# Smaller first node set (5, 7, 7, 6 blocks), and the second set's kept results fetched after the last scatters

## What was changed

The sets have 5, 7, 7 and 6 blocks in place of 7, 6, 6 and 6 (19 blocks still belong to the fixed visits). The pairs, the chunks' linear steps, the scatters and the fills are placed anew in the visits. The kept results of the first set are fetched between the two scatters of the last set, those of the second set behind all scatters; `combine` of the second set moves behind the first dynamic expert. The buffers of sums and kept results are placed anew.

```diff
-CHUNK_BLOCKS = ((4, 3), (4, 2), (4, 2), (4, 2))
+CHUNK_BLOCKS = ((3, 2), (4, 3), (4, 3), (4, 2))
...
-    PAIRS_AT = (3, 2, 3, 2, 2, 2, 1, 1, 2, 2, 2, 2, 2, 1, 1, 1, 1, 2, 1, 2, 1, 0, 0, 0)
+    PAIRS_AT = (3, 3, 2, 2, 2, 2, 1, 2, 2, 2, 1, 2, 2, 2, 1, 2, 2, 2, 2, 2, 1, 0, 0, 0)
...
-    LINEAR_AT = {v: CHUNKS[L0 + n] for n, v in enumerate((3, 5, 10, 12, 19, 21))}
+    LINEAR_AT = {v: CHUNKS[L0 + n] for n, v in enumerate((3, 6, 11, 14, 19, 21))}
     RANK_AT = {v + 1: c for v, c in LINEAR_AT.items()}
...
-    SEND_AT = [2 * (COMPLETE[0] + pairs_beside(CHUNKS[0]) + 2), 2 * (U0 + 1)]
-    SEND_AT += [min(2 * HEAD_U[v] + n, NG) for v, n in zip(RANK_AT, (8, 5, 8, 4, NG, NG))]
+    SEND_AT = [2 * U0, 2 * U0 + 3]
+    SEND_AT += [min(2 * HEAD_U[v] + n, NG) for v, n in zip(RANK_AT, (4, 2, 4, 2, NG, NG))]
...
-    FILL_AT = ([1 + e for e in range(X)], [9 + e // 2 for e in range(X)])
+    FILL_AT = ([1 + e for e in range(X)], [8 + e // 2 for e in range(X)])
...
-    COMBINE_AT = {AHEAD - 1: 6, AHEAD: 12}
+    COMBINE_AT = {AHEAD - 1: 6, AHEAD: 4}
...
                 if v == AHEAD - 1:
                     sp.wait_ge(s_hi2, STEPS * LOADS[AHEAD] + 1)
+                    sp.wait_ge(ch.lin, NB)
                     load_sums(SETS[1])
-                    sp.wait_ge(ch.lin, NB)
                     load_sums(SETS[2])
...
             for c, a, z in zip(CHUNKS, [RAW] + SEND_AT, SEND_AT):
                 gather_groups(a, z)
-                if c is SETS[STILL].chunks[0]:
+                if c is SETS[STILL].chunks[1]:
                     pool.wait_ge(s_none, 16 * STILL)
                     gather_kept(SETS[0])
-                    gather_kept(SETS[1])
                 send(c)
...
+            gather_kept(SETS[1])
             gather_kept(SETS[2])
...
             dve.wait_ge(s_combined[0], 2 * FIRST)
-            dve.wait_ge(s_combined[1], 2 * (RINGT * TH // 2 - FIRST))
```

More of the change, by code:

```diff
@@ L180, in gnn_moe_layer @@
     HALF, FIRST, SECOND = CHUNKS[0].z, SETS[0].z, SETS[1].z
-    assert STILL == 3 and L0 == 2 and 2 * SECOND + HALF <= NR * GT and (SECOND - FIRST) * D <= NR * GT * WIN
-    assert FIRST - HALF < CM
-    assert 3 * (BLOCKS - SECOND) * D <= KD * NA and RINGT * TH <= 2 * SECOND
-    COMBINE_AT = {AHEAD - 1: 6, AHEAD: 12}
-    assert sum(COMBINE_AT.values()) >= 2 * FIRST + 2 * 2 * -(-(RINGT * TH // 2 - FIRST) // 2)
+    THIRD = SETS[1].chunks[1].a
+    assert STILL == 3 and L0 == 2 and HALF <= CM and (FIRST - HALF + THIRD - FIRST) * D <= NR * GT * WIN
+    assert 2 * FIRST <= RINGT * TH and RINGT * TH + 2 * (SECOND - FIRST) <= NR * GT
+    assert (3 * (BLOCKS - SECOND) + SECOND - THIRD) * D <= KD * NA
+    COMBINE_AT = {AHEAD - 1: 6, AHEAD: 4}
+    assert sum(COMBINE_AT.values()) == 2 * FIRST
     SWEEP = [range(X) if k % 2 == 0 else range(X - 1, -1, -1) for k in range(len(SETS))]
@@ L418, in sums_at, with kept_place @@
             if z <= HALF:
-                return G[0:P, 2 * SECOND + a:2 * SECOND + z, :]
+                return xr[0:P, 0, a:z, :]
             if z <= FIRST:
-                return xr[0:P, 0, a - HALF:z - HALF, :]
+                return s_places[0:P, THIRD - FIRST + a - HALF:THIRD - FIRST + z - HALF, :]
+            if z <= THIRD:
+                return s_places[0:P, a - FIRST:z - FIRST, :]
             if z <= SECOND:
-                return s_places[0:P, a - FIRST:z - FIRST, :]
+                spare = 3 * (BLOCKS - SECOND)
+                return acc_places[0:P, spare + a - THIRD:spare + z - THIRD, :]
             return acc_places[0:P, a - SECOND:z - SECOND, :]
+        def kept_place(b, j):
+            return 2 * b + j if b < FIRST else RINGT * TH + 2 * (b - FIRST) + j
         def kept_at(b, j):
             if b < SECOND:
-                return G[:, 2 * b + j, :]
+                return G[:, kept_place(b, j), :]
             return acc_places[:, BLOCKS - SECOND + 2 * (b - SECOND) + j, :]
@@ L682, in gather_kept @@
                         if b < SECOND:
-                            pool.wait_ge(main.used, NG * GT + 2 * b + j + 1)
+                            pool.wait_ge(main.used, NG * GT + kept_place(b, j) + 1)
                         pool.indirect_dma_start(kept_at(b, j), None, r_d[s.index], bass.IndirectOffsetOnAxis(
```

## What the kernel has to compute

```python
def layer(x):
    x = x + gnn(layernorm(x)) 
    return x + ffn(layernorm(x))

def gnn(x, edge_src, edge_dst, edge_weight, weight, bias):
    support = x @ weight
    msgs = support[edge_src] * edge_weight[:, None]
    return segment_sum(msgs, edge_dst, num_segments=3125) + bias

def ffn(xf):                                # 8 experts, 256 -> 1024 -> 256
    top_w, top_i = top_k(xf @ Wg + bg, 2)
    top_w = softmax(top_w)
    w_dense = sum(one_hot(top_i, 8) * top_w[..., None], axis=1)
    out = 0
    for e in range(8):
        h = gelu(xf @ W1[e] + b1[e])
        out = out + w_dense[:, e:e + 1] * (h @ W2[e] + b2[e])
    return out
```

## Where the time went without the edit

| what | before |
|---|---|
| median of 3 runs | 838.7 us (837.53 to 841.73) |
| profiled execution, its own time | 838.46 us |
| its span | 836.4 us |
| TensorE matmul busy (PE) | 708.7 us (85%) |
| VectorE busy (DVE) | 508.1 us (61%) |
| ScalarE busy (ACT) | 364.7 us (44%) |
| GpSimd busy (POOL) | 574.5 us (69%) |

### One profiled run, no edit

How to read it: one execution, slowest core, us unless ns; L and a number is a source line. 1 busy time by engine, 2 the same in 40 slices (tenths; PEclk the granted TensorE clock), 3 DMA queues, 4 the chain that set the end, 5 groups by cost and what they waited for, 6 DMA issues and landing times.

```text
span 836.4 us, 15564 instructions
## 1 busy us (share of the span) xinstructions
PE 708.7 (85%) x5265; PEld 696.8 (83%) x5265; DVE 508.1 (61%) x1457; ACT 364.7 (44%) x662; POOL 574.5 (69%) x555
## 2 busy tenths in 40 slices
PE   0069999972997998977999999999999887899990
PEld 0069998862997998977999999999999887899990
DVE  5677633433344585774347878544677798857770
ACT  4735001110343353543244735535547564477760
POOL 5677777776777777777777777777778836153252
PEclk9999999985897998988999998999999998999995
DMA  9999974993788668975889798877776875847832
GB/s 236 336 308 297 294 188 141 277 270 116 218 260 247 191 192 259 284 215 158 244 238 285 225 273 292 253 203 241 248 242 218 264 215 153 259 112 223 232 73 25
DMA packets 114704, 188.36 MB, mean 225 GB/s; under 512 B 14458, under 2 KB 86589, under 8 KB 114496
## 3 DMA queue, kind: packets, MB, share of 16 engines
q0 software_dynamic: 27168, 69.05, 28.7%
q1 hardware_dynamic: 54796, 67.31, 27.9%
q10 hardware_dynamic: 32660, 50.99, 19.9%
HBM read 134.28 MB, written 53.01 MB: 224 GB/s over the span
## 4 chain that ended last, share of the span: by engine, by line
PE 53%; DMA 14%; DVE 11%; issue 10%; POOL 6%; POOLq 2%; ACT 2%; DVEq 1%; SPq 0%; ACTq 0%
PE ps_agg L931 21%; PE ps_o L1078 13%; PE ps_h L1063 12%; DMA result<-osw,add_i 6%; DMA G<-xn_d,src_t 5%; POOL G L655 2%; PE ps_m L990 2%; DMA x_sb<-in_x 2%; POOL y_d L669 2%; PE ps_y L1049 1%; PE ps_g L999 1%; PE ps_y L990 1%; DVE w_lo L1368 1%; DVE raw_bn L1214 1%; DVE h_lo L1601 1%
## 5 line engine op out<-in xcount | busy, mean ns | idle before, releaser
L655 POOL DMA_INDIRECT G<-xn_d,src_t x392 | 407.7, 1040 | 121.4 <-issue 89.4
L931 PEld LDWEIGHTS ps_agg<-S,G 128*128 128x128 f32 x1664 | 250.5, 238 | 30.6 <-issue 28.2
L931 PE MATMUL ps_agg<-S,G 128*128 128x48 f32 x1664 | 252.4, 318 | 27.7 <-DMA G<-xn_d,src_t 16.3
L849 ACT ACTIVATE hf<-ps_h,b_t 128x256 f32<-128x256 f32 x264 | 110.6, 470 | 218.3 <-PE ps_h L1063 211.0
L1063 PE MATMUL ps_h<-y_hi,w_hi 128*128 128x256 f32 x528 | 151.6, 287 | 4.0 <-DVE y_lo L1595 1.6
L1063 PE MATMUL ps_h<-y_hi,w_lo 128*128 128x256 f32 x528 | 148.7, 282 | 0.0
L1063 PE MATMUL ps_h<-y_lo,w_hi 128*128 128x256 f32 x528 | 148.1, 280 | 0.0
L1601 DVE TENSOR_TENSOR h_lo<-hf,h_hi 128x512 fp32r<-128x512 f32 x132 | 90.5, 691 | 82.7 <-ACT h_hi L852 81.6
L1368 DVE TENSOR_TENSOR w_lo<-w_raw,w_hi 128x1024 fp32r<-128x1024 f32 x104 | 125.0, 1225 | 0.8 <-ACT w_hi L805 0.4
L1078 PE MATMUL ps_o<-w_hi,h_hi 128*128 128x256 f32 x528 | 117.1, 304 | 0.0
L1331 DVE TENSOR_TENSOR S<-iota_w,rel_t 128x192 f32<-128x192 f32 x104 | 36.7, 358 | 123.0 <-PE ps_agg L931 111.6
(11 more groups left out here) (212 smaller groups left out, 655.7 us busy)
## 6 DMA issues: line engine op xcount, KB each, us to landing
w_raw<-in_L_ffn_W ACTq DMA_DIRECT2D x48, 1024.0 KB, 6.7
y_d<-fill SPq DMA_DIRECT2D x30, 388.5 KB, 9.5
yg<-y_d SPq DMA_DIRECT2D x35, 259.0 KB, 5.1
y_d<-fill SPq DMA_DIRECT2D x32, 259.0 KB, 10.0
G<-xn_d,src_t POOLq DMA_INDIRECT x392, 3.5
y_d<-fill SPq DMA_DIRECT2D x48, 129.5 KB, 7.9
w_raw<-in_L_ffn_W SPq DMA_DIRECT2D x4, 1024.0 KB, 14.9
r_d<-ost SPq DMA_DIRECT2D x12, 256.0 KB, 6.5
```

The source lines that it names most:

```text
L655: pool.indirect_dma_start(G[:, k, :], None, xn_d, bass.IndirectOffsetOnAxis(src_t[:, n, c:c + 1], 0)).then_inc(main.gathered[n % NR], 16)
L849: nc.scalar.activation(hf[:, j % 2, m, :], ps_h[:, j % 2, m * T:(m + 1) * T], ACT.Gelu, bias=b1_t[:, e * KH + c:e * KH + c + 1]).then_inc( ...
L931: return nc.tensor.matmul(ps_agg[:, k // GT % 2, m * WIN:(m + 1) * WIN], G[:, k, m * 128:(m + 1) * 128], S[:, k, :], start=start, stop=stop)
```

## A guess before measuring

It took the gathers' pace to bound the kernel up to the first expert tile; 36 - 14 - 14 - 3 = 5 us won, tail about even, 838.7 - 5 = 833.7, about 833 with a shorter hand-over; 8 in 10 between 819 and 849.

## On the chip

The kernel now needs 7.5% more time.

The changed kernel takes 902.3 us (median of 4 runs, 899.12 to 903.27) where the kernel before takes 839.5 us in the same measurement: a ratio of 1.0752, with a 95% interval of 1.0715 to 1.0789. It is 63 us slower. The profiled execution has a span of 901.1 us against 836.4.

What follows compares the result with a forecast made beforehand.

Steps and rivals of the forecast that it cites:

- The early start: Ahead of the first expert tile: four pairs of gathers fewer, so the fixed visits start about 36 us earlier.
- More groups of sums among the experts: In the fixed visits: the same 8 groups now lie between expert matmuls, 1.72 us each, 14 us back.
- What the sets' borders cost: At the second and third sets' first tiles: waits of about 12 us each instead of 5, 14 more, plus 3 clock.
- some slack to the last sum: Behind the last gather: GpSimd also stops for the late chunks' scatters, but slack remains; no time was charged for it.
- the waits for gathers: TensorE's waits for gathers, 14.8 us, were to stay as they were.
- The clock's price: In the fixed visits: some 3 us at a lower clock behind the longer waits for the sets' first tiles.
- The tail: Around the dynamic tiles: second set's additions moved, 3 us back for the adds, 2 won for TensorE, together about even.
- the strongest way to a slower end: Sets of 7 overflow more: one more dynamic tile (about 12 us) or two full bubbles, 847 us; slower overall 0.26.

## Review

### Why the prediction was wrong

The prediction was 833 us, in a range of 819 to 849, and the kernel took 902. By the traces, of the 69 us between the two some 3 are a smaller gain at the start, 32 the fixed visits, 24 two more dynamic tiles, which its sum didn't have, and 11 the tail behind tile 24.

**The early start: right.** Four pairs of gathers fewer ahead of the first expert tile were to bring it 36 us forward. It came 33 us earlier (174.4 us instead of 207.7).

**More groups of sums among the experts: right.** Eight groups at 1.72 us, 14 us back. The fixed visits have these eight more (1,280 matmuls of sums instead of 1,152, 16 to a group), and at the upper clock one is busy for 1.88 us, which makes 15.

**What the sets' borders cost: this is the step that failed.** The last chunk of the second and third set is ranked in the visit in whose middle the next set's first tile is transposed. For this the forecast took 14 us of longer waits of TensorE and 3 us of clock, and nothing for GpSimd, which "also stops for these scatters, but the last gather has some slack to the last sum"; it also kept the waits for gathers as they were.

The length of one wait was nearly right, 12 us forecast and 13.6 and 13.4 measured. But the row it started from was misread: its three waits before (26.2 us together) are those of tiles 0, 8 and 24 (the sets' first tiles are 0, 8, 16 and 24), and tile 16, the third set's first, had none. So these two waits grew from 5.8 to 27.0 us, by 21 and not 14. And GpSimd's stop wasn't free. GpSimd goes through its gathers and scatters in one order, and the scatters of a chunk now stand where its positions aren't known: it stood still for 52.6 us ahead of the last gather, where the kernel before did for 3. The last gather started 47.6 us later, and of the 29 us between it and the last group of sums 20 were used up. TensorE waited 7.0 us longer for gathers (21.8 against 14.8), and where its waits for tiles were taken away, waits for gathers came in their place, as the main cause below tells.

The whole of the fixed visits grew by 62.7 us (484.8 to 547.5, from tile 0 to tile 24), where 31 were forecast. By the traces 15 of them are the groups of sums, 22.8 longer waits for tiles (33.5 against 10.7, those of tile 24 among them), 7 longer waits for gathers, some 11 the lower clock, and some 4 the linear steps of two blocks that stood ahead of tile 0 before and were left out of the forecast (80 matmuls instead of 72 for them). The rest, 3 us, is in smaller waits.

**The clock's price was put at 3 us and is some 11.** This is an estimate: TensorE's busy time multiplied by (1 - granted clock), in windows of 1 us, makes 28 us in the fixed visits after and 17 before. It fits the expert matmuls of these visits, which are the same ones before and after: those of the second product were busy 6.9 us longer (162.2 against 155.3), those of the first no longer (145.0 against 145.4). Behind the second set's first tile the granted clock was 0.50 for some 15 us, with TensorE busy all the while, that is 1.2 GHz, and then 1.00, that is 2.4 GHz. The Trainium skill (TensorE: Matmul & The Clock Gate, Part 1) describes a gate with these two rates that passes half the pulses behind idle time; the trace agrees, by these numbers. How much of the 11 us belongs to the longer waits isn't shown: in the run where neither engine stopped long at the sets' borders (839.0 us) the same sum was still 28 us.

**The tail: put at even, and it cost 11 us behind tile 24.** The second set's kept results, fetched behind all scatters, delay the third set's, so that the fetches ended at 755 us instead of 709, and 28 additions instead of 20 stand in VectorE's order ahead of the copy of a tile's result. The forecast counted the additions (3 us) and not the 14 fetches ahead of them, so it missed that TensorE would wait: 16.1 us for VectorE. (Its 0.4 us for one addition doesn't follow from its row either: 0.95 us for three is 0.32 each, 2.5 us for eight and not 3; this changes nothing.) With the fetches and additions put back (beside scatters later in GpSimd's order and two tiles fewer), the stretch behind tile 24 was 144 us, as before the change; with two tiles fewer alone it was 155. Put back alone they gave 2 us, which the intervals don't separate from none (ratio 1.0730, 1.0661 to 1.0798, against 1.0752): the wait for VectorE fell to 3.1 us, but the fetches in that place delayed the fourth set's last scatters, and the wait for tile 24 grew from 6.5 to 13.5 us. So the move as a whole was near even after all, by a gain at tile 24 that the forecast didn't have; that is luck and not its reckoning.

**The number of dynamic tiles: named as the strongest way to a slower end, and it came twice over.** Sets of 7 blocks put more rows of the popular experts beyond the 256 places of a fixed tile. The sum had none; one more tile, at about 12 us, stood as a rival. Two came, for two experts whose overflow passes 256 rows by 21 and by 4, and the price of one was right. With the bound raised by 24 rows (25 rows left out) the kernel took 880.6 us, ratio 1.0497 (1.0412 to 1.0582), 21 us less, and the trace shows 24 us in that stretch. The count could have been had from the inputs before; the reference's routing gives 9 and 11.

**The main cause.** Of the 65 us between the two profiled spans, 29 are the loss in the fixed visits net of the early start, 24 are two more dynamic tiles, and 11 lie in the tail's later fetches and additions (of which a shorter wait for tile 24 gives most back). The largest, the fixed visits, lost 63 us; 15 are the groups of sums that the early start moved there, and the main cause of the rest, of which 19 us are shown by a run, is one event with two outlets: the positions of the second and third set's last chunks are known too late for both engines that need them. TensorE waits for the tile made of these rows, and GpSimd waits with its scatters and holds up all gathers behind them. From the positions to the tile's transpose it takes 13 us of scatters and load, which is TensorE's wait. Either outlet closed alone gave little or nothing: with scatters one to three groups later, 7 us, which the intervals hardly separate from none (ratio 1.0673, interval 1.0591 to 1.0756, against 1.0752, 1.0715 to 1.0789), though the last gather came 29 us earlier, with the waits for tiles kept at 13.5 and 13.1 us; with other rows in the two tiles, so that TensorE needn't wait, nothing (ratio 1.0780, 1.0713 to 1.0846), with two waits for gathers of 14.3 and 14.7 us in their place. On top of later scatters, nine dynamic tiles and the tail put back, the same tiles made of other rows, with no such wait in their place, took the kernel from 858.2 to 839.0 us, 19 us, and to the time of the kernel before (ratio 1.0007, 0.9974 to 1.0040).

Three things stay open. How the loss in the fixed visits divides between the two outlets can't be said, since they overlap. The tiles made of other rows were not run with the later scatters alone; that these scatters, and not the number of tiles or the tail, made the difference is read from the start of tile 16, ahead of which the other two edits change nothing: 564.8 us in the changed kernel, 553.8 with later scatters, 553.6 with the tiles made of other rows but a 14.7-us wait right behind, 533.2 with both and the other two edits. And whether ranking these chunks a visit earlier would help wasn't tried: by the kernel's own counts it needs two more pairs of gathers ahead of it, 21 us at 10.4 us a pair.

### What to carry to other kernels

An engine that works through one list in order, as GpSimd here with gathers for one consumer and scatters for another, turns a late input for one entry into a delay of all that follow; start from its full length and subtract only slack that the trace shows. When two engines wait for the same late event, taking one wait away can show nothing, because the other can take its place (13.5 us by 14.3 here); take both away before judging either. And where sizes decide how much data overflows a fixed buffer, count the overflow from the inputs before pricing the schedule: an overflow of four rows too many took a whole tile here, about 12 us.

### What the runs showed of the hardware that was not expected

TensorE's waits of 14 to 16 us cost it more than their length, by the matmuls behind them: 48 matmuls took 7.38 us against 5.75, and a group of sums behind a 14.3-us wait took 3.62 us where others took 1.88. Shorter ones did it too. In the run with later scatters, the two tiles made of other rows, nine dynamic tiles and the tail put back, TensorE was idle for 2.6 us ahead of a tile, at a granted clock of 1.00, and then worked without a break at 0.50:

```profile
370.00:374.00 4.00, 1.42 (x14) 1.29 (x13) 2.02 (x5) 1.19 (x3) 3.15 (x3) 1.00 1.06 264
378.00:382.00 4.00, 4.00 (x20) 4.00 (x20) 0.79 (x3) 0.00 (x0) 3.02 (x4) 0.50 1.03 383
382.00:386.00 4.00, 4.00 (x22) 4.00 (x20) 0.00 (x0) 0.00 (x0) 3.08 (x4) 0.50 0.75 250
```

(The columns are those of the stretches above: window, us, busy time and count of PE, PEld, DVE, ACT and POOL, granted clock, DMA share, GB/s.)

With the scatters placed later, GpSimd's five waits ahead of the last gather shrank by 31 us together, but one of them grew from 4.6 to 11.3 us, and a wait behind that gather grew from 5.1 to 24.9.

The gathers kept one pace ahead of the first tile, 46 in 60 us before and 47 after, and over all 392 of them GpSimd was busy 1.04 us for one before and 1.03 after. The Trainium skill (GPSIMD Engine Reference, Key points) names GpSimd as the only engine for gathering DMAs. By that, this pace, 1.3 us for one, can't be shared with another engine's queue; no run here tried one.
